# Paged attention in a fused block: values and transposes one unit later, page table read before the wait, new values fetched one sequence later

**Profiler page.** One profiled execution on the slowest core, in us unless ns is written; L12 is line 12 of the kernel. 1 busy time (PEld: TensorE's weight loads), 2 busy tenths in 40 slices (PEclk: granted clock), 3 DMA queues, 4 the chain that ended last, 5 costly groups with the idle time before them and its releaser, 6 DMA issues. The chain is left out here.

```text
span 1592.3 us, 30561 instructions
## 1 busy us (share of the span) xinstructions
PE 1478.0 (93%) x8307; PEld 1222.2 (77%) x8307; DVE 996.2 (63%) x2583; ACT 651.0 (41%) x1810; POOL 748.2 (47%) x861
## 2 busy tenths in 40 slices
PE   2899699999899999999899999899999999899998
PEld 2778476888678888888787888678888888787777
DVE  7544555377567777777544378567777777545443
ACT  1011222466544555555311466545555555312211
POOL 6041232266566766766520266676676666200300
PEclk9888799999999999999999999999999999999999
DMA  5710212400077777777421500077777777411201
GB/s 166 265 40 0 105 37 69 133 33 29 23 205 199 208 209 207 209 207 206 138 54 35 150 30 31 24 213 202 207 208 203 211 209 207 139 46 33 90 27 40
DMA packets 190487, 200.87 MB, mean 126 GB/s; under 512 B 26499, under 2 KB 150563, under 8 KB 189156
## 3 DMA queue, kind: packets, MB, share of 16 engines
q1 hardware_dynamic: 163412, 118.31, 24.6%
q0 software_dynamic: 27024, 81.95, 18.4%
HBM read 189.59 MB, written 10.57 MB: 126 GB/s over the span
## 5 line engine op out<-in xcount | busy, mean ns | idle before, releaser
L1558 POOL DMA_INDIRECT vb<-in_vrows,vidx x256 | 247.8, 968 | 120.0 <-issue 69.2
L1703 DVE CUSTOM_DVE_ANT_0 smin<-sps,mask 128x576 f32<-128x576 f32 x256 | 193.7, 756 | 156.4 <-PE sps L1582 136.7
L1610 PE MATMUL ops<-pT,vb 128*128 128x128 f32 x2048 | 271.2, 276 | 0.0
L1655 ACT COPY pT<-tps 128x512 f32<-128x512 f32 x256 | 149.8, 585 | 291.9 <-PE tps L1592 266.2
L1445 POOL TENSOR_TENSOR qc<-qc,qs 128x256 f32<-128x256 f32 x160 | 158.6, 1010 | 226.8 <-DVE qs L1425 226.7
L1610 PEld LDWEIGHTS ops<-pT,vb 128*128 128x128 f32 x2048 | 249.6, 193 | 0.0
L1553 POOL DMA_INDIRECT kq<-in_kpages,kidx x186 | 187.9, 1010 | 87.9 <-POOL vidx L1546 50.1
L1666 ACT ACTIVATE pm<-smin,low 128x544 f32<-128x544 f32 x256 | 191.9, 750 | 33.8 <-DVE low L1703 33.1
L1580 PE MATMUL sps<-kq 128*128 128x288 f32 x512 | 174.6, 423 | 12.5 <-DMA kq<-in_kpages 7.6
L1592 PE MATMUL tps<-cst,pm 128*128 128x128 f32 x1024 | 157.2, 276 | 6.7 <-DVE pm L1723 5.6
L1311 PE MATMUL pq<-wh,x3h 128*128 128x512 f32 x384 | 158.7, 413 | 4.1 <-PEq L152 4.1
(11 more groups left out here) (342 smaller groups left out, 2611.4 us busy)
## 6 DMA issues: line engine op xcount, KB each, us to landing
kq<-in_kpages SPq DMA_DIRECT2D x832, 64.0 KB
kq<-in_wqkv SPq DMA_DIRECT2D x48, 256.0 KB, 3.3
toep<-scratch_kpad SPq DMA_DIRECT2D x16, 512.0 KB, 4.6
worw<-in_wo SPq DMA_DIRECT2D x28, 256.0 KB, 2.7
rtab<-scratch_ropetab SPq DMA_DIRECT2D x2, 2048.0 KB, 10.7
scratch_vnew<-qc SPq DMA_DIRECT2D x64, 64.0 KB, 1.8
vn<-scratch_vnew SPq DMA_DIRECT2D x64, 64.0 KB
vb<-in_vrows,vidx POOLq DMA_INDIRECT x256
```

The source lines that it names most:

```text
L1558: pool.indirect_dma_start(vb[:, s, c, :], None, vrows, bass.IndirectOffsetOnAxis(vidx[:, s, c:c + 1], 0)).then_inc(v_in[s], 16)
L1610: last = pe.matmul(ops[:, s, h * P:(h + 1) * P], vb[:, s, c, h * HD:(h + 1) * HD], pT[:, us, c * P:(c + 1) * P], start=(h == 0 and c == 0) ...
L1655: act.copy(pT[:, us, :], tps[:, 0, :]).then_inc(pT_kept, 1)
L1703: dve.tensor_tensor_reduce(out=sm[:, us, :].rearrange("p (j n) -> p j n", j=2), in0=sps[:, us, :, 0:CA], in1=mask[:].rearrange("p (j n) -> ...
```

**Timings so far.**

| what | value |
|---|---|
| time, median of 3 | 1600.04 us (1594.94 to 1600.81) |
| profiled execution: its own time | 1594.71 us |
| its span in the profile | 1592.3 us |
| mean granted TensorE clock | 0.968 of full speed |
| PE busy over the span | 1478.0 us (93%) |
| PE busy from 540 to 600 us, inside the first attention phase | 59.51 of 60 us |
| DVE, ACT, POOL busy in the same 60 us | 45.33, 31.92, 41.67 us |
| granted clock there, DMA share | 1.00, 0.75 |

**Reference program.**

```python
L = NPP * PSIZE                       # 16 pages of 32 tokens
kc = k_cache[block_table].reshape(bsz, L, HK, D)
vc = v_cache[block_table].reshape(bsz, L, HK, D)
k_all = jnp.concatenate([kc, k], axis=1)
v_all = jnp.concatenate([vc, v], axis=1)
...
scores = jnp.einsum('bqhd,bkhd->bhqk', q, k_all) * SCALE
scores = jnp.where(valid[:, None, None, :], scores, -1e+30)
probs = jax.nn.softmax(scores, axis=-1)
o = jnp.einsum('bhqk,bkhd->bqhd', probs, v_all)
```

**Change tried.** TensorE's transposes lag the scores by three units where they lagged by two, and the values by four where it was three; `turn_fresh`, `values_fresh` and the engines' matching steps (`keep`, `keep_fresh`, `out`) move with them. SyncE reads a sequence's page numbers ahead of the wait for the key buffer (`qk_done`) where it read them behind it. The new values of sequence b are fetched in the round of sequence b + 1, behind a wait for `fresh_done` with the same number as before, b - 1 for round b.

```diff
-def load_pages(k, eng, hh, b, kq, done):
-    _, pages = k.nc.values_load_multi_w_load_instructions(
+def read_pages(k, b):
+    return k.nc.values_load_multi_w_load_instructions(
         k.table[0:1, bass.ds(b * NPP + PG, NPP - PG)], engines=[mybir.EngineType.SP], min_val=0, max_val=PAGES - 1,
...
+def load_pages(k, eng, hh, pages, kq, done):
     for j, page in enumerate(pages, PG):
...
         @block.sync
         def _(sp):
+            def new_values(b, s):
+                sp.dma_start(vn[:, s, :], vnew[bass.ds(b * HH * NS, HH * NS), :]).then_inc(vn_in[s], 16)
             def body(i, first):
                 for s in range(2):
                     b = i * 2 + s
-                    if not first:
-                        sp.wait_ge(qk_done, (b - 1) * HH)
                     if not (first and s == 0):
-                        load_pages(k, sp, hh, b, kq[s], k_in[s])
-                    if not first:
-                        sp.wait_ge(fresh_done, b - 1)
-                    sp.dma_start(vn[:, s, :], vnew[bass.ds(b * HH * NS, HH * NS), :]).then_inc(vn_in[s], 16)
+                        pages = read_pages(k, b)
+                        if not first:
+                            sp.wait_ge(qk_done, (b - 1) * HH)
+                        load_pages(k, sp, hh, pages, kq[s], k_in[s])
+                        if not first:
+                            sp.wait_ge(fresh_done, b - 1)
+                        new_values(b - 1, 1 - s)
             peeled(sp, NB // 2, body)
+            sp.wait_ge(fresh_done, NB - 2)
+            new_values(NB - 1, 1)
...
                     scores(i, m, first)
-                    if not (first and m < 2):
-                        turn((m - 2) % NU, u - 2)
-                    if m % HH == 1 and not (first and m < HH):
+                    if not (first and m < 3):
+                        turn((m - 3) % NU, u - 3)
+                    if m % HH == 2 and not (first and m < HH):
                         turn_fresh(j * 2 + 1 - m // HH, 1 - m // HH)
-                    if not (first and m < 3):
-                        values(i if m >= 3 else i - 1, (m - 3) % NU, u - 3)
-                    if m % HH == 2 and not (first and m < HH):
+                    if not (first and m < 4):
+                        values(i if m >= 4 else i - 1, (m - 4) % NU, u - 4)
+                    if m % HH == 3 and not (first and m < HH):
                         values_fresh(j, 1 - m // HH)
...
+                    if not (first and m < 3):
+                        keep((m - 3) % NU, u - 3)
                     if not (first and m < 2):
-                        keep((m - 2) % NU, u - 2)
                         act.wait_ge(rv_ready, u - 1)
...
-                    if m % HH == 1 and not (first and m < HH):
+                    if m % HH == 2 and not (first and m < HH):
                         keep_fresh(j * 2 + 1 - m // HH)
-                    if m % HH == 3 and not (first and m < HH):
-                        out(j * 2 + 1 - m // HH, 1 - m // HH)
+                    if m % HH == 0 and not first:
+                        out(b - 2, s)
```

More of the change, by code:

```diff
@@ L1296, in _ @@
                     sp.dma_start(wraw[:, c, :], wsrc[hh, j, :, c, :]).then_inc(wraw_in[c], 16)
+            pages = read_pages(k, 0)
             sp.wait_ge(wlow, (GROUPS - 2) * KC)
-            load_pages(k, sp, hh, 0, k.kq0, k.k_in0)
+            load_pages(k, sp, hh, pages, k.kq0, k.k_in0)
             for o in v_out:
@@ L1458, in project_phase @@
     k.end_phase(ctx)
-def load_pages(k, eng, hh, b, kq, done):
-    _, pages = k.nc.values_load_multi_w_load_instructions(
+def read_pages(k, b):
+    return k.nc.values_load_multi_w_load_instructions(
         k.table[0:1, bass.ds(b * NPP + PG, NPP - PG)], engines=[mybir.EngineType.SP], min_val=0, max_val=PAGES - 1,
-        skip_runtime_bounds_check_because="the table is clamped to the pages on the chip")
+        skip_runtime_bounds_check_because="the table is clamped to the pages on the chip")[1]
+def load_pages(k, eng, hh, pages, kq, done):
     for j, page in enumerate(pages, PG):
@@ L1639, in _ @@
             U = NB * HH
+            turn(NU - 3, U - 3)
+            values(NB // 2 - 1, NU - 4, U - 4)
             turn(NU - 2, U - 2)
@@ L1668, in _ @@
             peeled(act, NB // 2, body)
+            keep(NU - 3, NB * HH - 3)
             keep(NU - 2, NB * HH - 2)
@@ L1740, in _ @@
             scale(NU - 1, NB * HH - 1, NB - 1)
+            out(NB - 2, 0)
             keep_fresh(NB - 1)
```

**Effect.** The edit cost 5.3% of the run time.

The changed kernel takes 1681.33 us (median of four runs, 1677.87 to 1698.73) against 1600.42 us before: ratio 1.0527, 95% interval 1.0446 to 1.0609. It is slower, and by twice what was forecast. The profiled execution took 1677.87 us, its span is 1675.4 us, the mean granted clock 0.949 (before 1592.3 us and 0.968).

A forecast was written before the change was run, and what follows sets the result against it. SyncE's page loads behind the late fresh_done were taken to bound the attention phases: 10.06 + 12.2 us per two sequences, +0.7 us each over some 60, +42 us with the removed wait counted in, so 1641 us, range 1612 to 1668.

The forecast's parts named there:

- the first mechanism: SyncE's unchanged wait on fresh_done, whose matmul moves one unit later, holds back the new-values fetch and page loads; +42 us.
- The removed wait: TensorE's transposes no longer wait for scaled probabilities: 5.6 us in the whole run, 0.38 us in the sequence shown.
- SyncE is as full as TensorE, and is held until the sequence's last unit ends: Attention phases: SyncE's page-load cycle fills 10.44 us; its fresh_done wait then lasts until about 10.06 us behind the first scores.
- The sum for one sequence: SyncE's page-load loop: 10.06 + 12.2 = 22.3 us for two sequences, 11.15 each against 10.44, +0.7 us.
- A parallel chain of about the same length on GpSimd: GpSimd's gathers are also held back by the later values, in a chain about as long as SyncE's; no cost given.
- The way to the other side: Early table read absorbs most of SyncE's 3.70 us, a hidden wait for scores: about 1592 us; faster by over 0.5%: 0.08.

**Why the prediction named the right cause and missed the time.**

The prediction said 1641 us, range 1612 to 1668; the kernel took 1681.33 us. The direction and the first mechanism were right; the size was half of what it should have been, and the range missed. Two terms of the sum failed: the 0.7 us more for a sequence was too small, and the lower clock that follows the stalls was put at nothing.

**The main cause.** Letting the values lag the scores by one more unit makes two signals of TensorE about one unit (2.3 us) later: `fresh_done`, behind which SyncE fetches new values and then reads the table and loads 13 key pages, and `pv_done`, behind which GpSimd gathers values and then three key pages. Both fetch chains had little slack, and both end at the same place, the first scores of a later sequence. In the kernel before, for the scores at 575.26 us, SyncE's last page was issued by 573.18, 2.08 us ahead, and GpSimd's last key gather by 572.33, 2.93 us ahead, where about 2 us are needed. With the longer lag alone the kernel took 1.048 times the time of before; with SyncE's part alone 0.999 times. With SyncE's fetch released a sequence earlier the changed kernel took 1651.88 us, with GpSimd's key gathers put ahead of its value gathers 1703.83 us, with both repairs 1593.28 us, ratio 0.9988. So the 81 us are late keys and what follows from them, and either chain is enough to make them late. A cost of the lag on TensorE, ScalarE or VectorE is not seen beyond the interval of 0.9965 to 1.001; the two repairs were not tried in the kernel before, so a small cost could be hidden by a small gain of theirs.

**Point by point.**

- "The removed wait": TensorE's wait for scaled probabilities, 5.6 us before, is gone from the profile after. Right.
- "SyncE is as full as TensorE, and is held until the sequence's last unit ends": right. It waited 99.2 us for that matmul against 4.7 before, and TensorE 75.6 us for the pages against 7.6 us.
- The sum for one sequence, 0.7 us more, was too small. Predicted were 10.06 us from a sequence's first scores to its last matmul and 12.2 us from there to the scores after next, so 11.15 us a sequence; the trace has 10.22 and 12.46 us, so 11.34 us. The landing of the last page was taken as at least 1.8 us, from a store of the same size, and took 2.05 us. And before, a sequence took 10.39 us on average over a phase, not the 10.44 us of the one shown. That is 11.34 - 10.39 = 0.95 us a sequence, and over 62 spaces 59 us (an estimate: the last spaces of a phase are shorter than the loop's) where 42 had been forecast for 60. Another 7.5 us lie outside these spaces: the first new-values matmul comes 4.0 us later in the first phase and 4.4 us in the second, the tail is 0.9 us shorter. TensorE's idle time as measured grew by 61.4 us.
- The other step that failed is one left out: the sum counts waiting alone and puts the cost of the stalls in TensorE's clock at nothing. The same 8307 matmul instructions were busy 1499.7 us where they took 1478.0 before, 21.7 us more; 61.4 + 21.7 = 83.1 us is the whole growth of the span. In the two kernels as fast as before they took 1475.4 us (SyncE's part alone) and 1470.9 us (both repairs). From 470 to 770 us, inside the first phase, the granted clock was 1.00 before and is 0.96 after. Most of the long waits there are followed by a stretch at half clock (the changed kernel, windows around a wait of 2.19 us that ended at 667.56 us; PE busy and count, PEclk, DMA share, GB/s):

```profile
662.00:665.00 3.00, 3.00 (x21) 1.00 0.83 252
665.00:668.00 3.00, 0.81 (x3) 1.00 0.72 198
668.00:671.00 3.00, 3.00 (x16) 0.58 0.68 181
671.00:674.00 3.00, 3.00 (x19) 0.85 0.88 270
674.00:677.00 3.00, 3.00 (x21) 1.00 0.66 173
```

  After 2.19 us of idleness the mean is 0.58, close to the lower level of 1.2 GHz, and the unit that begins at 667.56 us takes until 671.20 us, 3.64 us, where one at full clock takes 2.34 us (587.09 to 589.43 us). The Trainium skill ("TensorE: Matmul & The Clock Gate", "What's actually happening") says that a block which watches how busy the array was sets the clock to half or full and to nothing between; values between, like 0.58 and 0.85, are then mixtures, which this trace agrees with. Not every such wait costs it: one of 2.51 us that ended at 622.00 us left the clock at 1.00 and the unit behind it at 2.35 us. A slow unit also raises `fresh_done` later, and the next pages with it.
- "A parallel chain of about the same length on GpSimd": named and not priced. With SyncE released early it alone holds the kernel at 1.0371 times the time before, with 51.7 us of waits for gathered pages. The two costs do not add: the kernel with both chains late is at 1.0527, and TensorE's scores wait for both sets of pages, so the later one decides.
- The way to the other side, that most of the 3.70 us between fetch and next pages is a wait which an early table read absorbs, is refuted: with SyncE's part of the change alone it left 3.67 and 3.44 us between fetch and next pages, and the time at 0.999 of before.

**Why the improved loop brings nothing even when repaired.** TensorE was already busy 294.31 of the 300 us from 470 to 770 us before, and the wait that the change removes was 5.6 us in the whole run. With both repairs a sequence takes 10.16 us, 0.23 us less than before, and SyncE works without a pause: 6.54 us for 13 page issues (0.50 us each) plus 3.4 to 3.7 us from the new-values fetch to the next page. Its rounds of 10.22 and 10.47 us are a limit next to the old one. The two phases shrink by 7.1 and 6.9 us in that profile while its span shrinks by 5.2 us: the first new-values matmul comes 2.4 us later (458.5 for 456.1 us), the stretch between the phases is 5.8 us longer and the tail 0.6 us. The longer lag makes the first such matmul of each phase a unit later, about 2.3 us (an estimate from the length of a unit); what the rest of the 5.8 us is was not followed up. The Trainium skill ("DMA: Bandwidth & Descriptors", "Issuing engines are not separate DMA queues") calls the sequencer's time to start a DMA usually small beside the transfer; here the 13 issues of 64 KB alone fill 6.54 of 10.2 us of the issuing queue, so in this kernel it is not small, and the measurement decides.

**Left open.** Why the kernel with only the gathers moved is slower than the changed one was not isolated; waits bunched into one in two sequences, pages that arrive 2.85 us behind their issue where it was 2.05, and the lower clock go with it. Nor is it shown why one long wait lowers the clock and another does not.

**What to carry to other kernels.**

When a pipeline stage is moved back by one step, list every semaphore that this stage raises and, for each, follow the queue that waits on it to the next use of what it fetches: an engine that looks 70% busy (GpSimd, 41.67 of 60 us before) may be a queue without slack. Where the fetch behind such a semaphore moves as well, work out its number anew: here the fetch went one sequence later and its wait kept the old number. Two fetch chains that meet at one wait must both be moved; repairing one shows only the other, and the profile names it by what the waiting instruction reads. Price a stall by what follows too: idle time on a full TensorE can bring stretches at half clock, here 21.7 us of longer busy time on top of 61.4 us of idle time.

**What the runs showed of the hardware.**

- The granted clock fell to a mean of 0.58 over 3 us after an idle time of 2.19 us, while waits of 0.60 and 1.63 us near 590 us and one of 2.51 us that ended at 622.00 us left it at 1.00; the stretch from 650 to 790 us ran at 0.93.
- In the changed kernel the last page load was issued 2.05 us before the scores that waited for it began; with SyncE's wait released early, the last indirect gather was issued 1.99 us before: two kinds of DMA, nearly the same tail. It is not fixed: for other page loads it was 1.8 to 3.5 us. The Trainium skill ("DMA: Bandwidth & Descriptors", "Anatomy of one DMA — SWDGE (gpsimd) path") puts the fixed cost of one DMA of GpSimd at about 2.0 us, mostly the confirmation that the last byte has landed; the 1.99 us of the gather agrees with it.
- Reading 13 page numbers into SyncE's registers, with the fetch before it, takes 3.4 to 3.7 us in these kernels, whether the wait for the key buffer stands in front of it or behind it. The exception is SyncE's early release, where some rounds have 4.7 us (583.64 to 588.38 us): there the queue waits for scores, 40.2 us in the run.
